# One table of half slots for every engine, a dozen steps moved in it, and attention B's stack issued by one engine

### What does this kernel compute?

```python
xn = _layernorm(x)                                   # x: 32 x 256 x 128
x = x + attn_A(xn) + ffn(xn)

def attn_A(x):                                       # 16 heads of 8
    scores = einsum('bhqd,bhkd->bhqk', q, k) / 8 ** 0.5
    probs = softmax(where(causal_mask, -1e12, scores))
    return (probs @ v) @ Wm + bm

def ffn(x):
    x = x + attention_B(_rmsnorm(x, w_ln1))          # q, k = [nope 32, rope 32], v = nope part
    xf = _rmsnorm(x, w_ln2)
    probs = softmax(xf @ Wgate + expert_bias)
    topk_p, topk_i = top_k(probs, 2)                 # normalised, one-hot to comb
    routed = einsum('ne,nec->nc', comb, experts(xf)) # silu(x Wg) * (x Wu) @ Wd, 8 experts
    return x + shared(xf) + routed
```

### Which lines change?

Each engine's round is written as two functions, `front` (preparation and joins) and `back` (products, norms, tails, experts), which are called for each of the 24 half slots h of a round: h = 2k ahead of unit k, h = 2k + 1 behind it. Each step's half slot stands in one table. With `LEAD = 0` the two functions run in the same round, and the banks of the score tiles are those of before. Most steps keep their place. Those that change it:

| engine | step | before | after |
|---|---|---|---|
| TensorE | `prep_x` and `setup_wvo` of the first round (c = -1) | behind unit 1 | ahead of unit 1 |
| TensorE | `tail_in` / `prep_qk`, `tail_out` / `prep_k2` | tail first | preparation first |
| TensorE | `moe_x`, `moe_sel` 0, `moe_yt` | behind units 7, 4, 6 | the next half slot, behind the norm or join there |
| VectorE | `prep_a1`, `prep_v` | ahead of units 4, 6 | behind them |
| VectorE | `max_row` 0, `moe_x` | behind unit 6 | ahead of unit 7, behind `prep_kk` |
| VectorE | `moe_hu` 0 | behind unit 0 | ahead of it |
| VectorE | `moe_route4`, `moe_route5` | behind unit 10, after the norm | ahead of unit 10 |
| VectorE | `norm` 0 / `prep_blo`, `norm` 3 / `max_row` 1 | norm first | norm second |
| ScalarE | `tail` / `prep_qk` | tail first | `prep_qk` first |
| ScalarE | `moe_yt` | ahead of unit 7 | behind it |
| ScalarE | its half of `stack_b` for sequences 1 to 3 | behind unit 0 | not issued there |
| GpSimd | `tail`, `moe_h` 0 | ahead of units 5, 6 | behind unit 6, ahead of unit 8 |
| SyncE | `stack_b` | 3 DMAs, round c for sequence c + 2 | 6 DMAs at the same place |

```diff
# the loop of TensorE (those of the other engines have the same form)
-            for c in range(-1, NB):
-                for k in range(12):
-                    now = 12 * c + k
-                    if k == 1:
-                        if soon and c >= 0:
-                            prep_x(n2)
-                        if before:
-                            pv_half(1, c - 1, 1)
...
-                    if n1 < NB:
-                        max_pair(br, n1, u)
-                    if c == -1:
-                        if k == 1:
-                            prep_x(n2)
-                            setup_wvo()
...
+            def front(c, h):
+                n1, n2 = c + 1, c + 2
+                soon = n2 < NB
+                if soon and h == P_X:
+                    prep_x(n2)
+                    if c < 0:
+                        setup_wvo()
...
+            for t in range(-12, 12 * NB - LEAD):
+                (c, k), (cb, kb) = divmod(t, 12), divmod(t + LEAD, 12)
+                now = t
+                front(c, 2 * k)
+                back(cb, 2 * kb)
+                if cb >= 0:
+                    exp_pair(kb // 6, cb, kb % 6)
+                if c < NB - 1:
+                    max_pair(k // 6, c + 1, k % 6)
+                now += 0.5
+                front(c, 2 * k + 1)
+                back(cb, 2 * kb + 1)
# the table, cut
+        LEAD = 0
+        P_X, P_PV3, P_PV0, P_NM0, P_ROPE0, P_JOIN0, P_KK, P_NM1, P_JOIN1, P_NM3, P_TIN, P_QK = 2, 2, 8, 10, 12, 14, 14, 16, 3, 3, 5, 5
+        V_XLO, V_A1, V_NM0, V_BLO, V_VV, V_KK, V_NM1, V_JOIN1, V_NM3, V_ROW1, V_ST, V_A0 = 2, 9, 10, 10, 13, 14, 16, 1, 3, 3, 5, 5
+        V_TAIL, V_JOIN0, V_ROPE0, V_ROW0, V_ST2, V_ROPE1, V_NM2, V_EMS, V_EXLO, V_EROUTE1, V_EXS, V_EROUTE3 = 7, 11, 11, 14, 13, 15, 21, 12, 16, 18, 14, 19
...
+        G_R0, G_ST, G_KS, G_R1, G_TAIL, G_KT, G_ROPE0, G_ST2, G_ROPE1, G_N, G_LO, G_RMS = 4, 6, 6, 8, 13, 14, 14, 16, 18, 18, 22, 12
+        G_H01, G_H23 = 16, 0
+        S_SA, S_ROW0, S_SB, S_ROW1, S_LX, S_ST = 12, 14, 17, 22, 12, 22
# ScalarE, behind its exponential of unit 0
-                        if body and n1 < NB:
-                            stack_b(e, w, n1, act_b, d_br[n1 % 2])
# SyncE
-                    if k == 9 and soon:
-                        stack_b(e, w, n2, sync_b, d_br[n2 % 2])
+                if soon and h == S_SB:
+                    stack_b(e, w, n2, sync_b + act_b, d_br[n2 % 2])
```

More of the change, by code:

```diff
@@ L221, in claim @@
         def claim(w, now, hold, *task):
-            free = ends if now >= 12 * NB + 1 else ends[:3]
+            free = ends if now >= 12 * NB - LEAD + 1 else ends[:3]
             i = free.index(min(free))
@@ L351, in moe_h, with spare_bank, exp_bank @@
                             ALU.mult).then_inc(done, 1)
-        def exp_bank(b, u):
-            return MX if b == NB - 1 and u % 2 else EX
+        def spare_bank(j):
+            return j > LEAD and (j - LEAD) % 2 == 1
+        def exp_bank(br, b, u):
+            return MX if b == NB - 1 and spare_bank(6 * br + u) else EX
         def exp_free(w, b, br, u):
-            g = unit(br, b, u)
-            if b == NB - 1 and g % 12 == 1:
+            g, j = unit(br, b, u), 6 * br + u
+            if b == NB - 1 and j == LEAD + 1:
                 w.wait_ge(s_mr, 12 * NB)
-            elif b == NB - 1 and g % 12:
+            elif b == NB - 1 and j > LEAD + 1:
                 w.wait_ge(s_pt, g - 1)
@@ L366, in exp_free, with max_bank @@
             else:
-                w.wait_ge(s_mr, 12)
-        def max_bank(b, u):
-            return EX if b == 0 and u % 2 else MX
+                w.wait_ge(s_mr, 12 - LEAD)
+        def max_bank(br, b, u):
+            return EX if b == 0 and u % 2 and 6 * br + u < 12 - LEAD else MX
         block = ctx.enter_context(nc.Block())
@@ L655, in _ @@
             y = {}
-            def moe_slot(c, k):
-                s1, s2, s3 = 1 <= c, 2 <= c, 3 <= c
-                if s3 and k == K_Y0:
+            def front(c, h):
[5 more added lines that the diff above has]
+                        setup_wvo()
+                if soon and h == P_ROPE0:
+                    prep_rope(n2, 0)
+                if c >= 0 and n1 < NB and h == P_JOIN0:
+                    join_max(0, n1)
+                if soon and h == P_KK:
+                    prep_kk(n2)
+                if c < 0 and h == 12:
+                    join_max(0, n1)
+                if c < 0 and h == 7:
+                    setup_wvt()
+                if c < 0 and h == 11:
+                    setup_row()
+                if c >= 0 and h == P_JOIN1:
+                    join_max(1, c)
+                if soon and h == P_QK:
+                    prep_qk(n2)
+                if n1 < NB and h == P_K2:
+                    prep_k2(n1)
+                if soon and h == P_NP:
+                    prep_nope(n2)
+                if soon and h == P_V:
+                    prep_v(n2)
+                if soon and h == P_ROPE1:
+                    prep_rope(n2, 1)
@@ new lines, in back @@
+            def back(c, h):
+                b0, b1, b2, b3 = 0 <= c < NB, 1 <= c <= NB - 1, 2 <= c <= NB - 1, 3 <= c <= NB - 1
+                if b1 and h == P_PV3:
+                    pv_half(1, c - 1, 1)
+                if b0 and h == P_PV0:
+                    pv_half(0, c, 0)
+                if b0 and h == P_NM0:
+                    norm(0, c, 0)
+                if b0 and h == P_NM1:
+                    norm(0, c, 1)
+                if b1 and h == P_NM3:
+                    norm(1, c - 1, 1)
+                if b1 and h == P_TIN:
+                    tail_in(c - 1)
+                if b1 and h == P_TOUT:
+                    tail_out(c - 1)
+                if b0 and h == P_PV1:
+                    pv_half(0, c, 1)
+                if b0 and h == P_PV2:
+                    pv_half(1, c, 0)
+                if b0 and h == P_NM2:
+                    norm(1, c, 0)
+                if b3 and h == P_Y0:
@@ L661, in moe_slot @@
                     moe_y(c - 3, 0)
-                if s3 and k == K_Y1:
+                if b3 and h == P_Y1:
                     moe_y(c - 3, 1)
-                if s2 and k == K_CT:
+                if b2 and h == P_CT:
                     moe_c(c - 2)
-                if s1 and k == K_YT:
+                if b1 and h == P_YT:
                     moe_yt(c - 1)
-                if s1 and k == K_MX:
+                if b1 and h == P_MX:
                     moe_x(c - 1)
-                if s1 and k == K_GATE:
+                if b1 and h == P_GATE:
@@ L671, in moe_slot @@
                     moe_gate(c - 1)
-                if s1 and k == K_G01:
+                if b1 and h == P_G01:
                     moe_g(c - 1, 0)
-                if s1 and k == K_U01:
+                if b1 and h == P_U01:
                     moe_u(c - 1, 0)
-                if s2 and k == K_G4:
+                if b2 and h == P_G4:
                     moe_g(c - 2, 2)
-                if s2 and k == K_SEL01:
+                if b2 and h == P_SEL01:
                     moe_sel(c - 2, 0)
-                if s2 and k == K_G23:
+                if b2 and h == P_G23:
@@ L681, in moe_slot @@
                     moe_g(c - 2, 1)
-                if s2 and k == K_U23:
+                if b2 and h == P_U23:
                     moe_u(c - 2, 1)
-                if s2 and k == K_SEL23:
+                if b2 and h == P_SEL23:
                     moe_sel(c - 2, 1)
@@ L807, in _ @@
-            now = 12 * NB
+            for t in range(-12, 12 * NB - LEAD):
[10 more added lines that the diff above has]
+                back(cb, 2 * kb + 1)
@@ L808, in _ @@
+            now = 12 * NB - LEAD
             moe_c(LAST - 1)
@@ L1128, in moe_out, with front @@
                 e.tensor_tensor(z, bk[:, 0:128], z, ALU.add).then_inc(f, 1)
-            def moe_early(c, k):
-                s1, s2, s3 = 1 <= c, 2 <= c, 3 <= c
-                if s1 and k == K_MS:
+            def front(c, h):
+                n1, n2 = c + 1, c + 2
+                soon, soon3 = n2 < NB, n2 + 1 < NB
+                if soon and h == V_XLO:
+                    prep_xlo(n2)
+                if soon and h == V_A1:
+                    prep_a1(n2)
+                if soon and h == V_BLO:
+                    prep_blo(n2)
+                if soon and h == V_VV:
+                    prep_v(n2)
+                if soon and h == V_KK:
+                    prep_kk(n2)
+                if c < 0 and h == 12:
+                    max_row(0, n1)
+                if c == 0 and h in (15, 19, 23):
+                    setup_experts(h // 4 - 3)
+                if c < 0 and h == 11:
+                    setup_row()
+                if c >= 0 and h == V_JOIN1:
+                    join_max(1, c)
+                if c >= 0 and h == V_ROW1:
+                    max_row(1, c)
+                if soon3 and h == V_ST:
+                    stats(n2 + 1)
+                if soon and h == V_A0:
+                    prep_a0(n2)
```

(206 more changed lines are left out.)

247 lines of the change are left out of this document (14 added, 233 removed).

### What did one profiled run look like?

How to read it: one execution, slowest core, us unless ns; L and a number is a source line. 1 busy time by engine, 2 the same in 40 slices (tenths; PEclk the granted TensorE clock), 3 DMA queues, 4 the chain that set the end, 5 groups by cost and what they waited for, 6 DMA issues and landing times.

```text
span 219.1 us, 5473 instructions; the slowest of 8 cores (216.0 to 219.1 us)
## 1 busy us (share of the span) xinstructions
PE 183.0 (84%) x2264; PEld 141.0 (64%) x2264; DVE 158.9 (73%) x368; ACT 95.6 (44%) x159; POOL 77.4 (35%) x94
## 2 busy tenths in 40 slices
PE   0548395967499999889999889999998999969974
PEld 0447374735388757668777567766776877658954
DVE  6699889695667885767889988568794136737693
ACT  3221224012246245476346435853555676635150
POOL 8479409189026079008146010230020230206200
PEclk9999769695559999999999999999999999999999
DMA  5975683200830310660320094000000000000000
GB/s 104 300 210 113 169 199 88 70 2 3 223 71 15 98 40 4 156 144 3 79 69 5 0 206 90 3 3 3 3 1 3 9 24 3 0 3 1 24 27 24
DMA packets 18457, 14.20 MB, mean 65 GB/s; under 512 B 6128, under 2 KB 14768, under 8 KB 18432
## 3 DMA queue, kind: packets, MB, share of 16 engines
q1 hardware_dynamic: 16576, 10.44, 19.4%
q10 hardware_dynamic: 1728, 3.15, 6.2%
q0 software_dynamic: 128, 0.26, 0.5%
HBM read 3.68 MB, written 0.52 MB: 19 GB/s over the span
## 4 chain that ended last, share of the span: by engine, by line
PE 59%; DVE 25%; ACT 7%; issue 4%; ACTq 2%; POOL 1%; DVEq 0%
PE ps L381 15%; PE pse L381 13%; PE psm L381 13%; PE psv L381 10%; DVE R L968 6%; ACT PT L1409 3%; PE ps L478 3%; ACTq L331 2%; ACT OT L1420 1%; DVE tc_ L939 1%; DVE rt L1055 1%; PE ps L556 1%; DVE rt L1087 1%; DVE th L1110 1%; DVE tc_ L267 1%
## 5 line engine op out<-in xcount | busy, mean ns | idle before, releaser
L968 DVE TRANSPOSE_TENSOR_REDUCE R<-psm 128x32 f32<-128x1024 f32 x42 | 52.3, 1246 | 19.4 <-PE psm L381 19.2
L1409 ACT ACTIVATE PT<-pse 128x1024 f32<-128x1024 f32 x42 | 43.0, 1024 | 32.5 <-PE pse L381 30.1
L381 PE MATMUL psm<-qsB,ks 63*128 63x512 f32 (+1 forms) x144 | 23.5, 433 | 2.4 <-DVE R L968 2.4
L381 PE MATMUL pse<-qsB,ks 64*128 64x512 f32 (+1 forms) x144 | 23.8, 437 | 0.0
L350 POOL TENSOR_TENSOR hT<-th,cbs 128x512 f32<-128x512 f32 x6 | 7.7, 1279 | 35.0 <-ACT cbs L1469 29.6
L381 PE MATMUL pse<-identb,maskb 64*128 64x256 bf16 x128 | 13.6, 295 | 6.0 <-ACT PT L1409 3.7
L1420 ACT ACTIVATE OT<-psv 128x512 f32<-128x512 f32 x16 | 9.6, 597 | 16.6 <-PE psv L381 16.6
L381 PEld LDWEIGHTS psm<-qsB,ks 63*128 63x128 f32 (+1 forms) x144 | 12.4, 190 | 5.3 <-DVE R L968 3.3
L381 PE MATMUL ps<-xs,wqx 128*128 128x256 f32 x72 | 12.5, 320 | 2.8 <-DVE wqx L1175 2.8
L381 PE MATMUL psm<-identb,maskb 64*128 64x256 bf16 x128 | 13.4, 291 | 1.6 <-DVE R L968 1.4
L381 PEld LDWEIGHTS pse<-qsB,ks 64*128 64x128 f32 (+1 forms) x144 | 12.1, 192 | 2.7 <-issue 0.6
(11 more groups left out here) (259 smaller groups left out, 420.2 us busy)
## 6 DMA issues: line engine op xcount, KB each, us to landing
qsB<-pB ACTq DMA_DIRECT2D x12, 256.0 KB, 5.2
qsB<-pB SPq DMA_DIRECT2D x12, 256.0 KB, 4.3
qsA<-pA SPq DMA_DIRECT2D x22, 64.0 KB, 2.1
ksA<-pA SPq DMA_DIRECT2D x22, 64.0 KB, 2.0
tables<-in_tables SPq DMA_DIRECT2D x1, 640.0 KB, 9.2
hT<-in_folds SPq DMA_DIRECT2D x1, 576.0 KB, 7.4
xs<-in_x SPq DMA_DIRECT2D x2, 256.0 KB, 6.2
out<-zz SPq DMA_DIRECT2D x4, 128.0 KB, 1.9
```

The lines of the kernel that those rows point to most:

```text
L381: return e.matmul(o, l, r, start=start, stop=stop, skip_group_check=True)
L968: e.tensor_reduce(red, max_bank(b, u)[:].rearrange("p i (c q) -> p (i c) q", q=32), AX.X, ALU.max, apply_transpose=True).then_inc(s_mr, 1)
L1409: e.activation(PT[g % 4], exp_bank(b, u)[:], ACT.Exp, scale=(8.0 ** -0.5, 0.125)[br]).then_inc(s_pt, 1)
```

### What were the times without the change?

| what | value |
|---|---|
| time, median of 3 (lowest to highest) | 220.62 us (220.45 to 220.81) |
| profiled execution: its own time / span of its slowest core | 220.95 us / 219.1 us |
| spans of the eight cores | 216.0 to 219.1 us, mean granted clock 0.938 to 0.961 |
| busy over the span: TensorE, VectorE, ScalarE, GpSimd | 84%, 73%, 44%, 35% |
| TensorE busy in 20-30, 30-40, 40-50, 50-60 us | 5.69, 7.47, 7.92, 5.86 of 10 us |
| VectorE busy in the same stretches | 9.31, 8.39, 8.56, 5.76 of 10 us |
| granted TensorE clock in the same stretches | 0.74, 0.84, 0.84, 0.50 |
| granted clock in 60-70 us, and from 70 us on | 0.71, 1.00 |
| chain that ended last, by engine | TensorE 59%, VectorE 25%, ScalarE 7%, issue 4%, ScalarE's DMA issues 2% |

### What was predicted before the run?

Limits in turn: VectorE in the first preparation round, TensorE waiting for ScalarE as attention starts, then TensorE. Terms -3.7 + 3.1 - 0.5 - 0.7 = -1.8 us gave 218.8 us, range 216.0 to 222.0.

### Faster or slower?

New time over old: 0.9911, so faster.

| | before | after |
|---|---|---|
| time, median | 220.72 us | 218.88 us |
| ratio, 95% interval | | 0.9911 [0.9886, 0.9937] |
| profiled execution: its own time / span of its slowest core | 220.95 / 219.1 us | 218.45 / 216.6 us |
| spans of the cores | 216.0 to 219.1 us | 213.9 to 216.6 us |

What follows compares the result with a forecast made beforehand.

Steps and rivals of the forecast that it cites:

- ScalarE's issues: ScalarE's three DMA issues of attention B's stack, rounds 0 and 1: removal gains 2.45 + 1.3 = 3.7 us; round 2 nothing.
- The term for round 1: ScalarE's issues in round 1 lie on the chain with 0.63 + 0.68 = 1.3 us, gained by removing them.
- SyncE has time to spare: SyncE takes over ScalarE's stack DMAs with several units to spare before the stack is read; no loss counted.
- prep_x ahead of unit 1: First preparation round: VectorE's second reduction begins about 3.1 us later; loss 3.1 us if nothing catches it.
- The other moves: Other moves on VectorE and GpSimd's later expert product spare in-order waits; estimated gain 0.5 us.
- The clock: Granted clock 0.50 between 50 and 60 us; a shorter wait brings full speed back earlier, about 0.7 us gained.

### Why the time came out as predicted, and which terms did not

**The main cause.** The kernel is 0.9% faster (220.7 to 218.9 us, ratio 0.9911) because three gains outweigh one loss, each isolated by putting one part back into the new kernel: ScalarE no longer issues DMAs between its exponentials, the experts' routing and `prep_v` no longer hold up work behind them, and against these `prep_x` of the first round now delays VectorE. With ScalarE's DMA issues put back it took 221.8 us, so they cost 2.9 us (3.6 by the ratios). With VectorE's routing back behind unit 10 it took 221.2 us (2.3; 3.4 by the ratios). With `prep_v` back ahead of the reduction of unit 6 it took 221.1 us (2.2; 2.9 by the ratios). Against that, with `prep_x` and `setup_wvo` of the first round put back behind unit 1 it took 215.4 us: that move costs 3.5 us (2.7 by the ratios).

The times are those of the slowest core, and they hold what its clock happened to be. The traces separate the two in part. Medians over the eight cores of the one profile of each kernel, in us; the last column is the time from the last exponential to the end on cores that kept full clock there:

| kernel | first exponential of round 0 | last exponential | from there to the end |
|---|---|---|---|
| old kernel | 52.3 | 187.9 (186.2 to 190.4) | 28.7 |
| new kernel | 53.7 | 187.5 (187.0 to 187.6) | 26.9 |
| new, ScalarE's issues put back | 53.5 | 189.5 | 26.9 |
| new, `prep_x` and `setup_wvo` put back | 50.7 | 184.5 | 26.9 |
| new, `prep_v` put back | 54.8 | 188.7 | 26.9 |
| new, routing put back | 53.7 | 188.2 | 28.7 |
| old, SyncE issues all six | 52.4 | 184.0 | 28.7 |
| old, `prep_v` behind the reduction | 50.5 | 186.3 | 28.7 |

So in the new kernel the issues are worth 2.0 us, `prep_v` 1.2, the routing 0.7 + 1.8 = 2.5, and `prep_x` costs 3.0.

**ScalarE's issues: right in cause, too high in round 1.** The prediction said that they hold back ScalarE's next exponential, by 2.45 us in round 0 and 1.3 us in round 1, and that their removal gains 3.7 us. The runs gave 2.9 to 3.6 us in the new kernel, and 2.7 to 2.9 us when this part alone was made in the old one (217.1 us). The term for round 1 was mis-sized: in the traces the first two exponentials of round 1 start 4.2 us apart in every kernel with the issues and 3.7 us in every one without, so they cost 0.5 us there. In round 0 they cost more than the 2.45 us in the old kernel, 3.4 us at exponential 7, and less in the new one, 1.5 us (medians of the eight cores). The timeline shows how: three issues took 2.94 us, and without them the exponential started at 55.25 instead of 58.58 us. "DMA: Bandwidth & Descriptors" of the Trainium skill, section "Issuing engines are not separate DMA queues", says that issuing from several engines saves only the sequencer's time to start the transfers. This trace agrees: a copy lands a median 5.0 us after its issue, whichever engine issues it, and what the split saved is issue time on SyncE (4.09 us for six). Its price is 0.6 to 1.0 us of issue for each between two exponentials (2.94, 1.91 and 1.86 us for three).

**SyncE has time to spare: wrong in round 0.** The prediction said that SyncE takes the stack's DMAs over with several units to spare before the stack is read. For the score units that held. But another step waits too: ScalarE may not overwrite pB before the six copies out of it have landed. They were issued from 55.70 us on, one after the other in 4.09 us, and the eviction waited 2.1 us for the last; the lead over the old kernel fell from 5.18 to 3.55 us there. With SyncE's issues alone in the old kernel seven of eight cores waited 1.15 to 2.11 us at the same eviction, and in the new kernel with ScalarE's issues put back none did. So the wait comes with one engine issuing all six, and in the new kernel it takes back more than half of what round 0 gains (3.6 us at exponential 4, 1.5 at exponential 7).

**prep_x ahead of unit 1: right in size.** It was said to delay VectorE's second reduction by 3.1 us and to cost that in full. The trace has 2.97 us, and putting the step back gained 2.7 to 3.5 us, with every exponential 3.0 us earlier.

**The other moves: mis-sized.** The term for all moves on VectorE and GpSimd was 0.5 us. Two of them alone are worth 2.2 to 2.9 us and 2.3 to 3.4 us. `prep_v` waited 1.99 us for TensorE in the round in which VectorE leads, ahead of a reduction whose scores were complete at 39.9 us and which began at 42.3 us. Moving it in the old kernel alone gave 217.6 us, 2.7 us less (1.6 us by the exponentials of the trace). The routing ran behind a step of the experts (`moe_hg`) that waits for ScalarE's tanh, and TensorE's product for the last exponential stands behind the routing's result in TensorE's order: 3.24 us from the last exponential to that product before, 1.43 us after, at full clock. Both waits could be read in the trace before.

**The clock: right in direction, incomplete.** The prediction gave 0.7 us for full speed coming back earlier in round 0. On the profiled cores the granted clock in 50 to 60 us went from 0.50 to 1.00, and exponentials 1 to 4 of round 0 took 7.02 us where they took 8.87, 1.85 us less; the old kernel's two best clocked cores there (0.84, then 0.99) took 7.6 to 7.7. TensorE had waited 2.79 us for ScalarE there before, and no longer does. But the low clock (half, 1.2 GHz) now stands at 30 to 40 us (0.50 to 0.60 on the eight cores, 0.72 to 0.85 before). In both kernels it falls at 24 to 26 us, while TensorE waits 3.3 to 3.4 us for VectorE. Before, TensorE then worked on and the clock was back at 32 us; after, with the later `prep_x`, it waits another 2.85 us up to 32.5 us, and the clock is back at 42 us. No run separates this low stretch from the rest of `prep_x`'s cost. On four of the eight cores the clock is low also in the last stretch, 0.50 on the slowest at 212 to 216 us; before, it was low there on two. "TensorE: Matmul & The Clock Gate" of the Trainium skill, section "What's actually happening", says that the gate sets the array's clock by how busy it has been recently. That fits the fall on these cores, behind TensorE's waits for the last sequence's routing, but four other cores had the same waits in the same run and kept 1.00. The windows of the slowest core at the end:

```profile
207.00:212.00 5.00, 3.99 (x16) 3.25 (x17) 3.19 (x6) 1.12 (x3) 0.00 (x0) 0.68 0.01 3
212.00:216.00 4.00, 1.94 (x10) 1.65 (x8) 0.58 (x2) 0.00 (x0) 0.00 (x0) 0.50 0.11 33
```

The columns are the stretch, its length, busy time of TensorE, its weight loads, VectorE, ScalarE and GpSimd, then the granted clock. This core needs 29.0 us from its last exponential to the end; a core of the same run at full clock needs 26.9 us. The slowest core before took 28.8 us. So the slowest core loses at the end the 1.8 us that the routing's move gained, and 0.3 more.

**Why the sum came out.** The forecast of 218.8 us is 0.1 us from the measured median, but partly by luck, by terms that cancel: the routing and `prep_v` (2.5 and 1.2 us by the traces) were put at 0.5 us together with all other moves, while the issues in round 1 were put 0.8 us too high, and the low clock at the end (2.1 us) and the wait for the stack (1.6 us of lead) were not in the sum. The single effects, by the medians of the times, add up to 2.9 + 2.3 + 2.2 - 3.5 = 3.9 us, and the change brings 1.8. By the traces they add up to 2.0 + 1.2 + 2.5 - 3.0 = 2.7 us, and old to new is 0.4 us at the last exponential and 1.8 behind it, 2.2 us. So, the clock of the slowest core left aside, the four parts account for the change within 0.5 us; the old kernel's cores alone lie 4 us apart, so this remainder has no cause shown, and none of the remaining moves was tried alone. The lead shrinks once more by 0.84 us at unit 9 of round 0. There the exponential stands behind an eviction (pB) that waits for GpSimd, and GpSimd for VectorE. This gap (3.84 us where it was 3.00) is in every kernel with the new table, whichever of the four parts was put back, and in none with the old one, so another of the moves makes it; which one is not shown.

### What carries over to other kernels?

In a kernel of several in-order engines, read for each moved step two things: what it waits for at its new place, and which ready instruction stands behind it. A step of 0.69 us that waited 2 us ahead of a reduction on the leading engine was worth 1.6 us to all that followed in the old kernel and 1.2 us in the new one, and DMA issues on a compute engine count as such steps. When a transfer moves to another issuer, look for the step that waits until its source is free, not only for the reader of its destination. Try the parts of a rescheduling one at a time: this change holds two parts each of which alone is faster than the whole (217.1 and 217.6 us against 218.9), and one that costs more than the whole gains (the kernel without it took 215.4 us). Where the time is that of the slowest of eight cores, compare the same instruction on all eight cores of both traces too, or the clock of one core passes for an effect of the edit.

### What did the runs show of the hardware?

A core can fall to half clock in one place of a run and not in the next core's same place: in the kernel after, cores 1, 2, 4 and 6 kept 1.00 to their last product and finished at 213.9 to 214.5 us, and cores 0, 3, 5 and 7 had 0.50 in 210 to 212 us and finished at 215.9 to 216.6 us. Before, cores 1, 3 and 6 had 0.50 to 0.67 in 50 to 60 us and finished 2 to 3 us behind the others, while cores 2 and 4 had 0.57 in 210 to 214 us and took 30.1 and 30.3 us from the last exponential to the end, where full clock takes 28.7. In the one profile of each kernel the number of cores with a low clock in this last stretch was 2 in the old kernel, 4 in the new, 0 with ScalarE's issues put back and 5 with SyncE's six issues alone in the old one. The slowest cores before and after are those with the lowest mean clock (0.938 and 0.942). What decides which core falls, and where, no run here shows.
